# Position and channel attention after non-local attention: the large attention on 64x64 matmul tiles, scores issued beside max units

### Which function is being tuned?

```python
def layer0(x):                                   # x: 16 x 64 x 64 x 64
    theta, phi, g = w_theta @ x, maxpool2(w_phi @ x), maxpool2(w_g @ x)
    beta = softmax(theta.T @ phi)                # 4096 x 1024 an image
    return gamma * w_o @ (g @ beta.T) + x

def layer1(x):
    p = bn_relu(conv3x3(x, w_pam1))
    q, k, v = wq @ p + bq, wk @ p + bk, wv @ p + bv
    p = gamma_pa * v @ softmax(q.T @ k).T + p    # 4096 x 4096 an image
    p = bn_relu(conv3x3(p, w_pam2))
    c = bn_relu(conv3x3(x, w_cam1))
    e = c @ c.T                                  # 64 x 64
    c = gamma_ca * softmax(max(e) - e) @ c + c
    c = bn_relu(conv3x3(c, w_cam2))
    return w_out @ (p + c) + b_out
```

### Which lines change?

The scores' and max units' contraction becomes 64 rows: the row of maxima and the ones go into places left free among the 64 part rows, and keys and queries are laid out so that even and odd key blocks lie in the lower and upper 64 partitions. A score tile and the max unit issued right behind it use opposite halves of the partitions. Each value tile is weighed with two 64x64 matmuls (four for a pair of tiles) in place of one 128x64, the two partition halves accumulating in two banks that `copy_num` and `take_num` add. Score tiles and max units have three PSUM banks each in rotation; ACT takes exponentials of one tile at a time; max units run six ahead. POOL still makes all eight quads of a whole step, but into a ring of 16 places, and ACT waits for the first sum (`duo_ready`) and no longer for the second. The value projection gains a matmul, the queries are written to both halves by POOL (two additions for one), the units for the first step are issued at other taps of the first convolution, and the next image's input comes in four parts, two of them late because the queries now lie in `x_in`.

```diff
-UNIT_TAPS = (9, 12, 15)
+UNIT_TAPS = (2, 10, 16)
 GROUPS = TILES[1] // GROUP
+DUO_GROUPS = ()
+SLOT = [g + sum(d < g for d in DUO_GROUPS) for g in range(GROUPS)]
+SLOTS = GROUPS + len(DUO_GROUPS)
+SLOT_RING = GROUPS + NCH
 PAIRS = (TILES[0] // 2, TILES[1] // 2)
 PAIRS_ALL = (PAIRS[0] + PAIRS[1]) * NCH
+EXPS = (PAIRS[0], TILES[1])
+EXPS_ALL = (EXPS[0] + EXPS[1]) * NCH
+AHEAD1 = 6
 TILES_ALL = (TILES[0] + TILES[1]) * NCH
 STEPS = 2 * NCH
-POOL_QUADS = (NCH - 1) * GROUPS + GROUPS // 2
+POOL_GROUPS = (NCH - 1) * GROUPS + GROUPS // 2
+QUADS = GROUPS - len(DUO_GROUPS)
+EVEN_QUADS = sum(g not in DUO_GROUPS for g in range(0, GROUPS, 2))
+POOL_QUADS = (NCH - 1) * QUADS + EVEN_QUADS
+DVE_QUADS = QUADS - EVEN_QUADS
 AHEAD = 5
...
 RINGS0 = [plan_ring0(b) for b in range(B)]
...
-PE_STEP1 = ("u0 s0 u1 p u0 s1 u1 s2 u0 u1 s3 w0 u0 u1 S w1 u0 s4 T u1 s5 u0 w2 A u1 u0 w3 u2 s6 s7 u1 u0 u2 w4 w5 "
-             "u1 s8 u0 s9 u2 w6 u0 s10 u1 u2 s11 w7 u0 m1 u2 w8 w9 u0 u2 s12 u1 s13 u0 w10 w11 u1 s14 u0 u2 s15 "
-             "w12 w13 r1 w14")
-ACT_STEP1 = "r e0 k e1 e2 e3 e4 e5 e6 e7 e8 e9 e10 e11 y e12 e13 e14 e15"
-DVE_STEP1 = "u u u u k u u u u u n0 u n1 u n2 u u c n3 u u u u u u u u u u u u y u u u u u u u f"
-PE_LAST1 = ("s0 p s1 s2 w0 w1 s3 s4 w2 S w3 s5 T w4 s6 s7 w5 w6 s8 m1 s9 w7 s10 w8 w9 s11 w10 s12 w11 s13 w12 s14 "
-             "s15 w13 w14")
-ACT_LAST1 = "r e0 k e1 e2 e3 e4 e5 e6 e7 e8 e9 y e10 e11 e12 e13 e14 e15"
-DVE_LAST1 = "k n0 q1 n1 n2 q3 n3 y q5 q7"
+PE_STEP1 = ("P1 x x p x x x w x w x x w x S x w A x x w T x x w x x w x x w x x w m x x w x x w x x w x x w x x w "
+             "r x x w")
+ACT_STEP1 = "e k e e e e e e e e e e e e e e e e e e e e e y e e e e e e e e r e e"
+DVE_STEP1 = "u u k u u u u u u u u n0 u c u u u n1 u n2 u u n3 u u u u u u u z u y u u f u u u u u"
+PE_LAST1 = ("P1 x x p x x x w x w x x w x S x w A x x w T x x w x x w x x w x x w m x x w x x w x x w x x w x x w "
+             "x x w")
+ACT_LAST1 = "e k e e e e e e e e e e e e e e e e e e e e e y e e e e e e e e e e"
+DVE_LAST1 = "k q1 n0 n1 n2 q3 n3 y q5 q7"
...
+FIRST_VISITS = {2: (((0, 0), (1, 0)), ((2, 0), (3, 0)))}
+FIRST_VISITS.update({c: (((0, c - 2), (2, c - 3)), ((1, c - 2), (3, c - 3))) for c in range(4, NCH)})
+FIRST_VISITS[3] = (((0, 1), (1, 1)),)
+FIRST_VISITS[4] = (((0, 2), (2, 1)), ((1, 2), (3, 1)))
+FIRST_VISITS[NCH - 1] += (((2, NCH - 3), (3, NCH - 3)),)
+FIRST_LATE = tuple((lt, kc) for kc in (NCH - 2, NCH - 1) for lt in range(QT))
+FIRST_ORDER = tuple(u for c in range(2, NCH) for visit in FIRST_VISITS[c] for u in visit) + FIRST_LATE
...
-        keys1 = sb("keys1", [P, L], BF16)
+        keys1 = sb("keys1", [P, L // 2], BF16)
         qall = sb("qall", [P, L])
-        q1 = qall[:, L // 2:L].bitcast(BF16)
+        q1 = x_in[:, L // 2:L].bitcast(BF16)
         half_a, half_b = qall[C:P, 0:CHUNK], qall[C:P, CHUNK:2 * CHUNK]
...
+        spill = qall[:, :].rearrange("p (s q) -> p s q", q=CHUNK)
         upper_lower = sb("upper_lower", [P, 2, CHUNK])
-        half_num = upper_lower[0:C, 0, :]
+        odd_num = upper_lower[:, 0, :]
         inv_t = upper_lower[:, 1, :]
-        ostage = quads[:, GROUPS - 2:GROUPS, :]
+        ostage = quads[:, 0:2, :]
         sums = sb("sums", [C, CHUNK])
         wnum = sb("wnum", [P, CHUNK])
+        normed = sb("normed", [P, CHUNK])
         inv_c = sb("inv_c", [P, CHUNK // 32])
         inv = sb("inv", [P, CHUNK])
...
+        def score_bank(c, t):
+            return work[:, (c * TILES[1] + t) % 3, :]
+        def key_block(kc):
+            h = C * (kc % 2)
+            return keys1[h:h + C, chunk(kc // 2)]
+        def pair_tiles(q):
+            i, j = q % QT, q // QT
+            return 2 * j * QT + i, (2 * j + 1) * QT + i
...
                 if b + 1 < B:
                     sp.wait_ge(y0_ready, duet_no(b, NCH // 2))
-                    sp.dma_start(x_in[0:C, :], x[b + 1]).then_inc(x_loaded, 16)
+                    for i in range(X_PARTS):
+                        if i >= X_PARTS // 2:
+                            done = (i - X_PARTS // 2 + 1) * (NCH // 2) - 1
+                            sp.wait_ge(exp_done, exp_no(b, 1, done, EXPS[1] + 2))
+                        sp.dma_start(x_in[0:C, i * part:(i + 1) * part], x[b + 1, :, i * part:(i + 1) * part])\
+                            .then_inc(x_part_in[i], 16)
                 for k in range(NCH // 2):
...
             def quad(b, c, g):
-                at = quad_no(b, c, g)
+                at, quads_done = group_no(b, c, g), quad_no(b, c, g)
                 slot = GROUP * (g % 2)
-                pool.wait_ge(exp_done, pair_no(b, 1, c, 2 * g + 2 + 2))
-                pool.wait_ge(quad_ready, at + 2)
-                nc.gpsimd.tensor_tensor(duos[:, :, :], probs[:, slot:slot + 2, :], probs[:, slot + 2:slot + 4, :],
-                                        ALU.add).then_inc(duo_ready, 1)
-                if g == 0:
-                    pool.wait_ge(ones_done, b * NCH + c + 1)
-                pool.wait_ge(duo_ready, at + 1)
-                nc.gpsimd.tensor_tensor(quads[:, g, :], duos[:, 0, :], duos[:, 1, :],
+                halves = probs[:, slot:slot + 2, :], probs[:, slot + 2:slot + 4, :]
+                pool.wait_ge(exp_done, exp_no(b, 1, c, GROUP * (g + 1) + 2))
+                if slots_free(b, c, g):
+                    pool.wait_ge(ones_done, slots_free(b, c, g))
+                if g in DUO_GROUPS:
+                    nc.gpsimd.tensor_tensor(slots(c, SLOT[g], 2), *halves, ALU.add).then_inc(duo_ready, 1)
+                    return
+                if quads_done:
+                    pool.wait_ge(quad_ready, quads_done)
+                nc.gpsimd.tensor_tensor(duos[:, :, :], *halves, ALU.add).then_inc(duo_ready, 1)
+                pool.wait_ge(duo_ready, at + 1 + 2)
+                nc.gpsimd.tensor_tensor(slots(c, SLOT[g])[:, 0, :], duos[:, 0, :], duos[:, 1, :],
                                         ALU.add).then_inc(quad_ready, 1)
...
-                nc.gpsimd.tensor_tensor(q1[C:P, chunk(c)], rest[C:P, c % 2, :], second[C:P, c % 2, :],
-                                        ALU.subtract).then_inc(queries_split, 1)
+                    pool.wait_ge(y0_ready, duet_no(b, NCH // 2))
+                for h in (0, C):
+                    last = nc.gpsimd.tensor_tensor(q1[h:h + C, chunk(c)], rest[C:P, c % 2, :], second[C:P, c % 2, :],
+                                                   ALU.subtract)
+                last.then_inc(queries_split, 1)
...
+            def query_tile(c, lt, kc):
+                h = C * (kc % 2)
+                return q1[h:h + C, c * CHUNK + lt * P:c * CHUNK + (lt + 1) * P]
+            def ring_free(b, user):
+                c, kind = RING1[user][1] or (0, None)
+                if kind == "sum":
+                    pe.wait_ge(total_taken, b * NCH + c + 1)
+                elif kind == "attn":
+                    pe.wait_ge(cam_w_ready, b + 1)
+                elif kind == "mix":
+                    pe.wait_ge(mix_split, mix_no(b, c) + 1)
+                elif kind == "row":
+                    pe.wait_ge(row_in, step_no(b, 1, c) + 1)
+                elif kind is not None:
+                    pe.wait_ge(max_done, tile_no(b, 1, c, kind + 1 + 2))
+            def max_unit(b, c, n):
+                if n == 0:
+                    pe.wait_ge(queries_split, b * NCH + c + 1)
+                ring_free(b, (c, n))
+                lt, kc = unit1(n)
+                halves(ring_bank((c, n)), query_tile(c, lt, kc), key_block(kc)).then_inc(smax_ready, 1)
...
-                    last = mm(mix_bank(c)[0:C, :], proj_p[:, :], pc[:, chunk(c - 1)])
+                    mm(mix_bank(c)[0:C, :], proj_p[:, :], pc[:, chunk(c - 1)], stop=False)
+                    last = mm(mix_bank(c)[0:C, :], proj_v[:, :], normed[:, :], start=False)
...
-            def score_pair(b, layer, c, par, q):
-                pe.wait_ge(exp_done, pair_no(b, layer, c, q + 1))
+            def score_pair(b, c, q):
+                pe.wait_ge(exp_done, exp_no(b, 0, c, q + 1))
                 for t in (2 * q, 2 * q + 1):
-                    if layer:
-                        last = halves(work[:, t % 4, :], keys1[:, t * P:(t + 1) * P], q1[:, chunk(c)])
-                    else:
-                        last = mm(work[:, t % 4, :], keys[:, t * P:(t + 1) * P], qs[:, c % 3, :])
+                    last = mm(work[:, t % 4, :], keys[:, t * P:(t + 1) * P], qs[:, c % 3, :])
                 last.then_inc(scores_ready, 1)
+            def score_tile(b, c, t):
+                pe.wait_ge(exp_done, exp_no(b, 1, c, t))
+                h, tile = C * (t % 2), pair_tiles(t // 2)[t % 2]
+                own = tile % QT
+                halves(score_bank(c, t), key_block(tile // QT)[:, own * P:(own + 1) * P],
+                       q1[h:h + C, chunk(c)]).then_inc(scores_ready, 1)
             def weigh_pair(b, layer, c, par, q):
-                pe.wait_ge(exp_done, pair_no(b, layer, c, q + 1 + 2))
```

(159 more changed lines are left out.)

250 lines of the change are left out of this document (113 added, 137 removed).

### Where does the old version spend its time?

The page is one execution under the profiler, slowest core; times in us unless marked ns, Lnnn a source line. Parts: engine busy times, 40 slices in busy tenths (PEclk is TensorE's granted clock), DMA queues, the critical chain, the costliest instruction groups (busy, mean ns, idle before and its releaser), DMA issues.

```text
span 978.2 us, 12808 instructions; the slowest of 8 cores (974.3 to 978.2 us)
## 1 busy us (share of the span) xinstructions
PE 886.3 (91%) x4908; PEld 419.7 (43%) x4916; DVE 683.0 (70%) x1088; ACT 496.7 (51%) x616; POOL 548.0 (56%) x330
## 2 busy tenths in 40 slices
PE   5999999798899889879989989989899899889897
PEld 2443465343334334324654436554333334333364
DVE  8689367878777777745677865678777777775543
ACT  6466522355455455445646663235455546445532
POOL 8523411589889888853211233119889888887500
PEclk9799999899999999999999999989999999999999
DMA  4000100000000000000000000000000000000001
GB/s 102 1 0 1 44 1 1 1 1 1 1 2 1 1 1 1 2 1 0 17 16 12 0 1 1 1 1 1 1 1 1 1 1 1 1 2 1 1 11 33
DMA packets 3196, 6.45 MB, mean 7 GB/s; under 512 B 1152, under 2 KB 1408, under 8 KB 3072
## 3 DMA queue, kind: packets, MB, share of 16 engines
q1 hardware_dynamic: 2912, 5.60, 2.6%
q10 hardware_dynamic: 224, 0.04, 0.0%
HBM read 3.54 MB, written 2.10 MB: 6 GB/s over the span
## 4 chain that ended last, share of the span: by engine, by line
PE 64%; DVE 28%; ACT 3%; issue 3%; POOL 1%; DMA 0%; another core or an unknown queue 0%; ACTq 0%
PE acc L539 30%; PE work L539 20%; PE ring L539 13%; DVE mx L1301 10%; DVE mx L1346 3%; DVE pc L1391 2%; DVE keys L1594 2%; DVE mx_cols L1316 1%; ACT coarse L1004 1%; ACT probs L1078 1%; DVE y_pad L1408 1%; DVE c_pad L1412 1%; DVE inv L1364 1%; DVE upper_lower L1374 1%; PE acc L847 1%
## 5 line engine op out<-in xcount | busy, mean ns | idle before, releaser
L1078 ACT ACTIVATE probs<-work 128x1024 f32<-128x1024 f32 x320 | 316.2, 1022 | 273.6 <-PE work L539 254.9
L1301 DVE TENSOR_REDUCE mx<-ring 128x1 f32<-128x512 f32 x414 | 272.8, 687 | 106.3 <-PE ring L539 100.6
L481 POOL TENSOR_TENSOR duos<-probs 128x1024 f32<-128x1024 f32 x120 | 282.6, 2355 | 79.6 <-ACT probs L1078 51.9
L539 PE MATMUL acc<-probs,pt_ct 128*64 128x512 f32 x1024 | 260.8, 598 | 3.7 <-ACT probs L1078 2.1
L539 PE MATMUL ring<-keys,qall 128*64 128x512 bf16 (+1 forms) x756 | 168.0, 390 | 14.3 <-DVE mx L1301 7.2
L488 POOL TENSOR_TENSOR quads<-duos 128x512 f32<-128x512 f32 x120 | 158.2, 1318 | 37.4 <-PE acc L539 29.0
L539 PE MATMUL work<-qall,keys 128*64 128x512 bf16 x1024 | 160.9, 387 | 0.0
L539 PEld LDWEIGHTS acc<-probs,pt_ct 128*64 128x64 f32 x1024 | 76.1, 137 | 80.1 <-issue 52.3
L539 PEld LDWEIGHTS ring<-keys,qall 128*64 128x64 bf16 (+1 forms) x764 | 54.1, 109 | 117.0 <-DVE mx L1301 66.5
L539 PEld LDWEIGHTS work<-qall,keys 128*64 128x64 bf16 x1024 | 69.1, 112 | 70.8 <-issue 40.4
L539 PE MATMUL work<-y_pad,w 128*128 128x512 f32 x288 | 89.1, 449 | 2.2 <-DVE y_pad L1399 2.2
(11 more groups left out here) (146 smaller groups left out, 912.0 us busy)
## 6 DMA issues: line engine op xcount, KB each, us to landing
out<-quads SPq DMA_DIRECT2D x16, 128.0 KB, 2.4
x_in<-in_x SPq DMA_DIRECT2D x4, 256.0 KB, 5.2
x_in<-in_x SPq DMA_DIRECT2D x1, 1024.0 KB, 8.7
pc<-in_w_c SPq DMA_DIRECT2D x1, 576.0 KB, 6.0
pc<-in_w_c2p SPq DMA_DIRECT2D x1, 288.0 KB, 6.3
pc<-in_w_c2c SPq DMA_DIRECT2D x1, 288.0 KB, 7.3
idn<-in_ident SPq DMA_DIRECT2D x1, 64.0 KB, 5.8
wi<-in_w_in ACTq DMA_DIRECT2D x1, 32.0 KB, 4.1
```

Source lines behind the costliest of these rows:

```text
L481: nc.gpsimd.tensor_tensor(duos[:, :, :], probs[:, slot:slot + 2, :], probs[:, slot + 2:slot + 4, :], ALU.add).then_inc(duo_ready, 1)
L539: return nc.tensor.matmul(o, a, r, start=start, stop=stop)
L1078: nc.scalar.activation(probs[:, s % 8:s % 8 + 2, :], work[:, s % 4:s % 4 + 2, :], ACT.Exp).then_inc(exp_done, 1)
L1301: v.tensor_reduce(mx[:, par, lt, kc:kc + 1], ring[:, bank, :] if isinstance(bank, int) else bank, AX.X, ALU.max).then_inc(max_done, 1)
```

### How fast was the old version?

| | |
|---|---|
| median of 3 runs | 980.4 us (980.03 to 980.59) |
| profiled execution, its own time | 980.04 us |
| its span, slowest core | 978.2 us (cores 974.3 to 978.2) |
| busy share of the span | PE 91%, DVE 70%, POOL 56%, ACT 51%, PE weight loads 43% |
| busy in the 120 us from 300 to 420 us, inside the large attention | PE 112.1, POOL 102.2, DVE 91.0, ACT 64.3 us; granted clock 1.00 |
| chain that ended last | PE 64%, DVE 28%, ACT 3%, issue 3%, POOL 1% |

### What was predicted before the run?

POOL's eight groups, 30.7 us a step, were taken to bound the large attention, with PE needing about 25. The terms 980.4 - 41 - 3 + 4 gave 940 us; the forecast was 941 us, range 924 to 966.

### What happened to the run time?

New time over old: 0.9521, so faster.

The change takes the kernel from 980.4 us to 933.4 us (933.02 to 933.55): a ratio of 0.9521, 95% interval 0.9504 to 0.9537.

What follows compares the result with a forecast made beforehand.

Steps and rivals of the forecast that it cites:

- PE is the fullest engine and sets the step: Large attention before the change: PE is the fullest engine, busy 112 of 120 us, POOL 102; what the change removes lies on PE.
- The scores and max units fall by 7 to 10 us a step, and PE then needs about 25: Large attention: overlap on opposite partition halves cuts about 22 us a step by a third to a half; PE needs about 25.
- Weighing keeps its 16 us: Large attention: weighing on PE stays at 16 us a step, twice the matmuls running four together in place of two.
- The step can't follow PE down; POOL makes eight groups of 3.84 us, 30.7 us: Large attention: POOL's work stays, 3.84 us from duo to duo where it hardly waits, 30.7 us for a step's eight groups.
- The ring takes away POOL's wait for PE, 7.6 us in four steps, and most of its 8.8 us for ACT may go: Large attention: 16 places end POOL's 7.6 us wait at the quads; earlier exponentials may end most of 8.8 us for ACT.
- From 34 to about 31 us, 2.9 us a step and 41 us in all: Large attention: each step falls from 34 to about 31 us, saving 2.9 us; 14 steps on a core give 41 us.
- The rest adds 1 us (3 gained in the two last steps and the first max units, 4 lost to late waits and the doubled additions): Two last steps and first max units may give 3 us; late fixed-order waits and doubled query additions take perhaps 4 back.
- If opposite halves do not overlap, about 1,065 us: Large attention, strongest way to end slower: weighing takes 32 us a step, 14 steps of some 40 or more; slower given 0.10.

### Why was the prediction right?

**Main cause.** Before the change, PE, with the DVE work that it waits for, set the step of the large attention: with two thirds of POOL's additions left out, the old kernel still took 34.1 us a step in place of 34.7, and 964.9 us in all. The change runs the scores and max units four matmuls at a time on opposite partition halves, which lowers this wall to 29.7 us a step (measured with POOL relieved in the same way, 905.6 us in all); put back on 128 rows, with all else kept, they brought the step to 36.6 us and the kernel to 1006.6 us. POOL, whose work of 2.35 + 1.27 us a group was left as it was, then became the wall at 31.26 us a step, and the kernel took 933.4 us. The step is the larger of the two walls, and both had to move:

| hand-overs round POOL | old tiles | new tiles |
|---|---|---|
| as before | 980.4 us, 34.70 a step | 965.8 us, 33.40 a step |
| ring and earlier release | 973.9 us, 34.13 a step | 933.4 us, 31.26 a step |
| POOL relieved | 964.9 us, 34.10 a step | 905.6 us, 29.73 a step |

Each part alone gives about 6 or 14 us, both together 47. On the old tiles the ring meets PE's wall at 34.1 us; the 0.6 us a step that it does give is a multiplication of DVE that no longer ran into an addition of POOL (1.29 us before, 0.69 with the ring). The new tiles without the ring meet POOL, which waits 2.03 us a step for PE's sums of the step before.

**PE is the fullest engine and sets the step.** Right: with POOL relieved the old step was still 34.10 us.

**The scores and max units fall by 7 to 10 us a step, and PE then needs about 25.** The mechanism is right and its size is off. In the chains of waits, two tiles and two units went from 0.87 us (kernel before) to 0.43 (changed kernel, POOL relieved), 7 us over 16 such pairs. But with POOL relieved PE was busy 32.1 us of a step before and 28.0 after, 4 us less and not 7, and it stood idle another 2.0 and 1.7 us, so that the wall fell by 4.4 us, from 34.1 to 29.7. Where the other 3 us of PE's went was not taken apart. The miss cost the forecast nothing because POOL stood at 31.3 us anyhow, 1.5 us above PE's wall; that it stood above is in part luck.

**Weighing keeps its 16 us.** Right for its own time: 0.86 us for a pair of tiles with either form, among neighbours of the same height (number of contraction rows). What the step did not see is that the weighing's form matters for its neighbours. With the weighing alone on 128 rows and POOL relieved, the kernel took 938.6 us in place of 905.6. Had only the scores been moved to 64x64 tiles, PE's wall would have stood at 31.8 us a step, above POOL's. The traces have 0.12 to 0.16 us for each change of height at a granted clock of 1.00. The Trainium skill's page "TensorEngine Tiling (Array Packing)" (Tiling Modes, Key Properties) says that a change of tiling mode, not merely of tile, drains TensorE; the traces agree.

**The step can't follow PE down; POOL makes eight groups of 3.84 us, 30.7 us.** Right, and the step that carried the forecast. Measured were 3.87 us a group, 31.0 us, and in each step one second sum of 1.60 us in place of 1.27, in all 31.26.

**The ring takes away POOL's wait for PE, 7.6 us in four steps, and most of its 8.8 us for ACT may go.** Right: with the new tiles and the old hand-overs POOL still waited 2.03 us a step for the sums, and in four steps of the changed kernel it waited 2.0 us for ACT ahead of its first sums.

**From 34 to about 31 us, 2.9 us a step and 41 us in all.** This term was too small. 31 groups in 134 us are 34.6 us a step, which the prediction took as 34; two marks of the same step give 34.70. The saving was 3.44 us a step in the middle of each image's attention and 2.26 us in the step before the last.

**The rest adds 1 us (3 gained in the two last steps and the first max units, 4 lost to late waits and the doubled additions).** Not taken apart in full. The two last steps alone gained 2.40 and 2.56 us, and the kernel gained 2.6 us ahead of its first mark. But the steps before the last gained only 2.26 us each, and 0.8 us was lost behind the last mark, so that the kernel as a whole gained 46.7 us by the spans.

**If opposite halves do not overlap, about 1,065 us.** They do overlap: the four matmuls of a tile and its unit start within 0.01 us of each other. Undoing the overlap for scores and units alone brought 1006.6 us, so the danger was real in size, though by an estimate up to 4.5 us a step of that is the changes of height, which the prediction did not have. Letting the max unit take the tile's own half changed nothing (933.3 us), and with POOL relieved it cost only 0.44 us a step, because the unit then runs beside the next tile or the weighing.

### What carries over to other kernels?

Relieve the engines one at a time in thought, and better on the chip: cut the work of the second-fullest one and read the step; the wall that stays tells what a change to the first can be worth, and waits for that second engine, harmless before, are to be cleared in the same change. Take the length of a repeated step from two marks of the same instruction some steps apart: that gave 34.70 us where the count in a window, rounded, had given 34. Look for the odd step too, since the saving of the middle steps did not hold for the last ones. When matmuls are moved to tiles of fewer rows, move their neighbours in the same stream too, even those that gain nothing themselves: here that was worth 33 us of 938.6.

### What did the runs show of the hardware?

A change of tile height in PE's stream costs time at both ends. In the chain of the changed kernel with scores on 128 rows and weighing on 64, eight weighing matmuls take 1.02 us, against 0.86 where the scores are on 64 rows too, and the column pair behind them 0.34 us against 0.22. It was 0.28 us for each pair of weighed tiles.

The two partition halves took their matmuls independently of each other. With the max unit on its tile's own half and POOL relieved, two f32 weighing matmuls started at 281.97 us on one half, ahead of the bf16 max unit before them in the program, which started at 282.09 us on the other.

DVE and POOL held each other up at two DVE instructions that take both operands from SBUF. DVE's timeline of the kernel after, then POOL's:

```profile
268.33 1.02 DVE L1457 TENSOR_TENSOR mx_cols<-mx,mx_cols 128x4 bf16<-128x4 f32 x1
```

```profile
266.96 2.35 POOL L597 TENSOR_TENSOR duos<-probs 128x1024 f32<-128x1024 f32 x1 [0.17 <-POOL quads L600]
```

An addition of 4 columns takes 1.02 us and ends at 269.35, just behind POOL's at 269.31; in the kernel before it took 0.33 us (279.05 to 279.38), again ending just behind an addition of POOL (279.34). In the old kernel with POOL's two additions cut to one, no such addition ran beside it, and it took 0.18 us; the multiplication before the projection took 0.69 us there and 1.29 in the kernel before. The other way round:

```profile
257.09 0.84 DVE L1541 TENSOR_TENSOR normed<-wnum,inv 128x512 f32<-128x512 f32 x1
```

```profile
257.45 1.60 POOL L600 TENSOR_TENSOR quads<-duos 128x512 f32<-128x512 f32 x1
```

POOL's addition begins while DVE multiplies and takes 1.60 us in place of 1.27; the next duo starts 4.20 us after the one before it and not 3.87. With POOL as the wall, that once a step is the 0.3 us between 31.0 and 31.26. No run moved this one meeting in the changed kernel, so its cause is read from the times alone. The Trainium skill's page "SBUF — State Buffer" (SBUF: two separate sides) says that the two engines share a pair of ports which one of them holds for a whole instruction, and counts a DVE operation with two SBUF inputs among those concerned; the times agree.
